# One gather per pair of batches, its sum taken by TensorE, and the first tail's stores on ScalarE's queue

### What is the reference?

```python
for _ in range(NB):
    logits = _rms(x, norm_pre_w) @ compete_w.T + compete_b
    vals, idx = jax.lax.top_k(jnp.swapaxes(logits, 1, 2), K)
    wgt = jax.nn.softmax(vals, axis=-1)
    wx = x @ write_w.T + write_b
    gathered = jnp.take_along_axis(wx[:, None], idx[..., None], axis=2)
    written = jnp.einsum('bsk,bskd->bsd', wgt, gathered)
    ws = _rms(ws + written, norm_post_w)
    q = (x @ wq.T + bq).reshape(B, L, H, hd)
    kk = (ws @ wk.T + bk).reshape(B, S, H, hd)
    vv = (ws @ wv.T + bv).reshape(B, S, H, hd)
    att = jax.nn.softmax(jnp.einsum('blhd,bshd->bhls', q, kk) * scale, axis=-1)
    ctx = jnp.einsum('bhls,bshd->blhd', att, vv).reshape(B, L, D)
    x = _rms(x + ctx @ out_proj_w.T + out_proj_b, norm_post_w)
```

### What was edited?

A pair's four ranks are now on 128 partitions (2 batches x 4 ranks x 16 slots), with the logits repeated for every rank, so that one indirect transfer brings 128 whole rows. A matrix `wsel` holds the softmax weights at the places of the slots, and eight matmuls with the gathered rows as the stationary operand sum and turn them at once. `sum_rows` is gone from VectorE, and the copies of constants for it go to the kernel's start. In head 1 VectorE takes `written(0)` ahead of the second pair's top rows, and TensorE takes four pieces of the values ahead of the second pair's columns. ScalarE issues tail 0's two stores; before, SyncE issued them on the queue of the loads. TensorE has six matmuls on the identity ahead of its first work.

```diff
         def gather_rows(pool, t, pr):
-            for k in range(K):
-                pool.indirect_dma_start(out=rowsG[k][h, :], out_offset=None, in_=xn_d[t][0:2 * T * (2 * pr + 2), :],
-                                        in_offset=bass.IndirectOffsetOnAxis(ap=gidx[pr][0:64, k:k + 1], axis=0))\
-                    .then_inc(rows_in[k], 16)
-        def sum_rows(dve, t, pr, k):
...
+            rows = xn_d[t].rearrange("(r h) c -> r (h c)", h=2)
+            pool.indirect_dma_start(out=rowsG[pr], out_offset=None, in_=rows[0:T * (2 * pr + 2), :],
+                                    in_offset=bass.IndirectOffsetOnAxis(ap=gidx[pr][:, 0:1], axis=0))\
+                .then_inc(rows_in[pr], 16)
...
             def pe_columns(pe, pr):
-                pe.wait_ge(xb_ok, 2 * K * t + K * pr + K)
-                for j in range(4):
-                    last = nc.tensor.transpose(psX[pr][:, j * P:(j + 1) * P], Xb[:, j * P:(j + 1) * P], ident[:])
+                pe.wait_ge(w4_ok, 4 * (2 * t + pr) + 4)
+                pe.wait_ge(rows_in[pr], 16 * (t + 1))
+                for c in range(NC):
+                    last = nc.tensor.matmul(psX[pr][:, 32 * c:32 * c + 32], rowsG[pr][:, c * P:(c + 1) * P], wsel[pr][:],
+                                            start=True, stop=True, skip_group_check=True)
                 last.then_inc(xbt_ps, 1)
...
-                values(0, 0, 2)
+                values(0, 0, 4)
                 pe_columns(pe, 1)
-                values(0, 2, 4)
+                values(0, 4, 6)
                 keys_turned(0)
                 pe_write(pe, 1, 0, NC)
-                values(0, 4, 6)
+                values(0, 6, 7)
                 written(1)
-                values(0, 6, NC)
+                values(0, 7, NC)
...
             def dve_program(dve, logit):
-                top_rows(dve, t, 1, logit)
-                top_index(dve, t, 1, logit)
...
-                written(0)
-                for k in range(K):
-                    if k == 0:
-                        dve.wait_ge(xbt_ps, 1)
-                    sum_rows(dve, t, 1, k)
+                if t == 0:
+                    top_rows(dve, t, 1, logit)
+                    top_index(dve, t, 1, logit)
+                    written(0)
+                    top_weights(dve, t, 1)
+                    written_columns(0)
+                else:
+                    written(0)
+                    top_rows(dve, t, 1, logit)
+                    written_columns(0)
+                    top_index(dve, t, 1, logit)
+                    top_weights(dve, t, 1)
+                workspace(0)
...
+                    for _ in range(6):
+                        nc.tensor.matmul(ps_nat[:, 0:512], ident[:],
...
+                    nexth.pe_columns(pe, 0)
                     pe.wait_ge(lg_ev, B)
-                    pe.wait_ge(hc_dup, 3)
+                    pe.wait_ge(hc_rows, 3)
                     fold_logits(fold_ps)
-                    nexth.pe_columns(pe, 0)
                     nexth.pe_write(pe, 0, 0, NC)
...
                     def store(m, p):
-                        if first:
-                            wait(sp, x1_ok, m + 1)
-                            sp.dma_start(xn_tiles[1][m, :, :], x1s[p]).then_inc(xn_out[1][m // 16][p], 16)
-                            wait(sp, xt_ev, m + 1 if m < NT - 1 else NT + 1)
-                            sp.dma_start(x1T_d[m, :, :], x1T if m < NT - 1 else y).then_inc(x1T_out, 16)
...
-                        if first and m in (29, 30):
-                            for k in (2 * m - 58, 2 * m - 57):
-                                sum_rows(dve, 1, 0, k)
+                        if first and m == 29:
+                            nexth.dve_bias(dve)
...
                     def next_square(m, p):
...
                         nc.scalar.activation(junk, x1s[p], ACT.Square, accum_out=stat2[p][:, 0:1]).then_inc(ssq2_ok, 1)
+                        act.dma_start(xn_tiles[1][m, :, :], x1s[p]).then_inc(xn_out[1][m // 16][p], 16)
...
+                    def store_columns(m):
+                        wait(act, xt_ev, m + 1 if m < NT - 1 else NT + 1)
+                        act.dma_start(x1T_d[m, :, :], x1T if m < NT - 1 else y).then_inc(x1T_out, 16)
```

More of the change, by code:

```diff
@@ L68, in build @@
         xn_d = [nc.dram_tensor(f"x{t}_natural_scratch", [2 * B * T, C // 2], fp32).ap() for t in range(2)]
-        rows_in = [sem(f"rows_in_{k}") for k in range(K)]
+        rows_in = [sem(f"rows_in_{pr}") for pr in range(2)]
         xn_out = [[[sem(f"x{t}_natural_out_{pr}_{p}") for p in range(2)] for pr in range(2)] for t in range(2)]
-        fold_ps, top_ok, idx_ok, sel_ok, e4_ok, w4_ok, xb_ok = (
-            sem(v) for v in ("fold_ps", "top", "index", "sel", "e4", "w4", "Xb"))
+        fold_ps, top_ok, idx_ok, sel_ok, e4_ok, w4_ok = (
+            sem(v) for v in ("fold_ps", "top", "index", "sel", "e4", "w4"))
         ident = sb("ident", [P, P])
@@ L79, in build @@
         sumsq_w = sb("sumsq_w", [P, 32])
-        fold = sb("fold", [P, 2, S])
-        dup = sb("dup", [P, Q, 2, S])
+        fold = sb("fold", [P, S])
+        dup = sb("dup", [P, Q, K * S])
+        kmask = sb("kmask", [P, K])
+        wmask = sb("wmask", [P, 2, S])
+        wsel = [sb(f"wsel_{pr}", [P, 2 * S]) for pr in range(2)]
         tiny = sb("tiny", [P, 4])
@@ L91, in build @@
         nprec = sb("nprec", [P, NC])
-        top8 = sb("top8", [P, 16])
+        top8 = sb("top8", [P, 24])
         idx8 = sb("idx8", [P, 8], mybir.dt.uint32)
-        gidx = [sb(f"gidx_{pr}", [64, K], mybir.dt.uint32) for pr in range(2)]
+        gidx = [sb(f"gidx_{pr}", [P, 1], mybir.dt.uint32) for pr in range(2)]
         base = sb("base", [P, 2])
@@ L112, in build @@
         npq, sumq, npb = cut(48256, 256), cut(48512, P), cut(50688, C)
-        rowsG = [cut(48640 + 512 * k, 512) for k in range(K)]
-        Xb = sb("Xb", [P, 512])
+        rowsG = [cut(48640 + C * pr, C) for pr in range(2)]
         weights = {"wr": (wr_T, [W0[:, 1024 * a:1024 * a + 1024] for a in range(8)]),
@@ L146, in build @@
         c_act = sem("const_act")
-        hc_base, hc_dup, hc_in = (sem(f"head_const_{v}") for v in ("base", "dup", "in"))
+        hc_base, hc_rows, hc_in = (sem(f"head_const_{v}") for v in ("base", "rows", "in"))
         condb = cut1(16384, B * TD)
@@ L202, in constants_dve @@
             step(nc.vector.memset(sumsq_w[:], 1.0))
+            head_constants_dve(dve)
             dve.wait_ge(cin, 10 * 16)
@@ L223, in head_constants_dve @@
         def head_constants_dve(dve):
[L224 to L232, removed]
+            dve.wait_ge(c_id, 3)
+            nc.vector.tensor_reduce(base[:, 0:1], ident[:, 64:P], AXX, ALU.add).then_inc(hc_base, 1)
+            nc.vector.tensor_reduce(kmask[:], ident[:].rearrange("p (b k s) -> p k b s", b=2, k=K), AXXY, ALU.add)\
+                .then_inc(hc_rows, 1)
+            nc.vector.tensor_reduce(wmask[:], ident[:].rearrange("p (b k s) -> p b s k", b=2, k=K), AXX, ALU.add)\
+                .then_inc(hc_rows, 1)
+            nc.vector.tensor_copy(dup[:].rearrange("p q (k s) -> p q k s", k=K),
+                                  ident[:].rearrange("p (q o r) -> p q o r", q=Q, o=1)[:, :, :, 0:S]
+                                  .broadcast_to([P, Q, K, S])).then_inc(hc_rows, 1)
             nc.vector.tensor_reduce(sumq[:, 0:32], ident[:].rearrange("p (q r) -> p r q", q=Q), AXX, ALU.add)\
                 .then_inc(hc_base, 1)
-            dve.wait_ge(hc_base, B + 2)
+            dve.wait_ge(hc_base, 2)
+            for pr in (1, 0):
+                nc.vector.tensor_scalar(base[:, pr:pr + 1], base[:, 0:1], float(T), 2.0 * T * pr + 0.25, ALU.mult,
+                                        ALU.add).then_inc(hc_rows, 1)
+                dve.wait_ge(hc_rows, 5 - pr)
             nc.vector.tensor_copy(sumq[:, 32:P].rearrange("p (q r) -> p q r", q=Q - 1),
                                   sumq[:, 0:32].rearrange("p (o r) -> p o r", o=1).broadcast_to([P, Q - 1, 32]))\
-                .then_inc(hc_dup, 1)
+                .then_inc(hc_rows, 1)
         def constants_act(act):
@@ L277, in fold_logits @@
             for q in range(Q):
-                for b in (2, 3):
-                    last = nc.tensor.matmul(fold_to[32 * b:32 * b + 32, q * TQ:(q + 1) * TQ], dup[:, q, :, :],
-                                            lgacc[:, b, :], start=True, stop=True, skip_group_check=True)
+                for b in range(2):
+                    last = nc.tensor.matmul(fold_to[64 * b:64 * b + 64, q * TQ:(q + 1) * TQ], dup[:, q, :],
+                                            lgacc[:, 2 + b, :], start=True, stop=True, skip_group_check=True)
@@ L296, in top_index @@
             dve.wait_ge(top_ok, 4 * t + 2 * pr + 1)
-            nc.vector.max_index(idx8[h, :], top8[h, 0:8], logit[h, :]).then_inc(top_ok, 1)
+            nc.vector.max_index(idx8[:], top8[:, 0:8], logit).then_inc(top_ok, 1)
             dve.wait_ge(top_ok, 4 * t + 2 * pr + 2)
[L299 to L302, removed]
```

(110 more changed lines are left out.)

62 lines of the change are left out of this document (22 added, 40 removed).

### What does the profiler show before the change?

One profiled execution on the slowest core, in us unless ns is written; L12 is line 12 of the kernel. 1 busy time (PEld: TensorE's weight loads), 2 busy tenths in 40 slices (PEclk: granted clock), 3 DMA queues, 4 the chain that ended last, 5 costly groups with the idle time before them and its releaser, 6 DMA issues. The chain is left out here.

```text
span 1018.7 us, 15572 instructions
## 1 busy us (share of the span) xinstructions
PE 970.3 (95%) x5296; PEld 568.3 (56%) x5296; DVE 729.2 (72%) x1049; ACT 587.7 (58%) x993; POOL 427.9 (42%) x189
## 2 busy tenths in 40 slices
PE   2999999999999989999999999999799999999995
PEld 1444444444444435766667666666476666666662
DVE  6999999999999984455555555565534666766666
ACT  3888888888888842545555555565414323233332
POOL 8999999999999831000000000010100233323231
PEclk9999999999999999999999999999899999999998
DMA  4577767768867447769988889995386798888886
GB/s 162 178 227 255 246 217 257 249 215 262 254 214 230 138 130 262 228 190 258 301 292 295 292 288 301 348 287 175 134 335 208 231 322 294 304 287 295 296 294 213
DMA packets 130514, 253.72 MB, mean 249 GB/s; under 512 B 10577, under 2 KB 77009, under 8 KB 130449
## 3 DMA queue, kind: packets, MB, share of 16 engines
q1 hardware_dynamic: 129680, 250.77, 74.5%
q0 software_dynamic: 768, 2.10, 0.8%
HBM read 164.48 MB, written 83.89 MB: 244 GB/s over the span
## 5 line engine op out<-in xcount | busy, mean ns | idle before, releaser
L1189 PE MATMUL bank<-work 128*128 128x256 f32 (+1 forms) x992 | 237.0, 382 | 0.6 <-PEq L754 0.3
L1232 PE MATMUL bank<-work 128*128 128x512 f32 (+1 forms) x504 | 228.4, 596 | 2.6 <-DVE work L1325 2.6
L990 PE MATMUL bank<-work,ident 128*128 128x512 f32 x384 | 188.6, 614 | 20.4 <-DVE work L877 19.1
L1189 PEld LDWEIGHTS bank<-work 128*128 128x128 f32 x992 | 181.3, 190 | 35.4 <-issue 16.2
L1232 PEld LDWEIGHTS bank<-work 128*128 128x128 f32 x504 | 96.2, 191 | 97.8 <-issue 94.7
L1547 POOL TENSOR_TENSOR work<-work 128x1024 f32<-128x1024 f32 x30 | 70.7, 2357 | 186.4 <-DVE work L1378 186.4
L327 POOL DMA_INDIRECT work<-x_natural_scratch,gidx x16 | 14.8, 928 | 301.8 <-DVE gidx L301 298.2
L1300 DVE TENSOR_TENSOR work<-bank,sbias 128x256 f32<-128x256 f32 x64 | 27.1, 424 | 143.8 <-PE bank L1189 138.4
L990 PEld LDWEIGHTS bank<-work,ident 128*128 128x128 f32 x384 | 65.9, 191 | 105.8 <-issue 78.2
L990 PE MATMUL bank<-work 128*128 128x511 f32 x256 | 120.4, 593 | 0.0
L869 DVE SCALAR_TENSOR_TENSOR work<-work,decay 128x512 f32<-128x512 f32 x128 | 98.8, 830 | 0.0
(11 more groups left out here) (167 smaller groups left out, 1376.7 us busy)
## 6 DMA issues: line engine op xcount, KB each, us to landing
x_natural_scratch<-work SPq DMA_DIRECT2D x64, 512.0 KB, 5.1
work<-x_natural_scratch SPq DMA_DIRECT2D x64, 512.0 KB, 5.1
work<-in_kT SPq DMA_DIRECT2D x32, 512.0 KB, 3.8
work<-in_xT SPq DMA_DIRECT2D x32, 512.0 KB, 3.9
x0T_scratch<-work SPq DMA_DIRECT2D x32, 512.0 KB, 3.3
work<-x0T_scratch SPq DMA_DIRECT2D x32, 512.0 KB, 6.2
x1T_scratch<-work SPq DMA_DIRECT2D x32, 512.0 KB, 3.1
work<-x1T_scratch SPq DMA_DIRECT2D x32, 512.0 KB, 6.0
```

The lines of the kernel that those rows point to most:

```text
L990: return nc.tensor.matmul(ps[:, at:at + n], w, v, start=start, stop=not start, skip_group_check=True)
L1189: last = nc.tensor.matmul(ps_s[p], xTb[p][:, c, :], Amat[:, i, :, c * 32:c * 32 + 32], start=(c == 0), stop=(c == NC - 1))
L1232: last = nc.tensor.matmul(ps_o[:, cols], attT[:, k * P:(k + 1) * P], Bmat[k][:, i, cols], start=(k == 0), stop=(k == 1), skip_group_check= ...
```

### What were the times without the change?

| what | value |
|---|---|
| time, median of 3 (lowest to highest) | 1020.41 us (1019.72 to 1021.09) |
| the profiled execution's own time | 1020.55 us |
| its span | 1018.7 us |
| TensorE (PE) busy | 970.3 us, 95% of the span |
| VectorE (DVE) busy | 729.2 us, 72% |
| ScalarE (ACT) busy | 587.7 us, 58% |
| GpSimd (POOL) busy | 427.9 us, 42% |
| TensorE's share in 700 to 735 us | 27.03 of 35.00 us, granted clock 0.91 |
| TensorE's share in 372 to 395 us | 19.37 of 23.00 us, granted clock 1.00 |
| TensorE's share in 440 to 700 us | 260.00 of 260.00 us, granted clock 1.00 |
| four transposes of a pair's sum | 0.66 us |
| 80 matmuls of a projection at full clock | 4.52 us |
| 8 matmuls of a tail's output product at full clock | 3.43 to 3.67 us |

### What did the forecast say?

The prediction took TensorE to bound the kernel, so only the heads could pay: head 1 -4.5 us and head 0 -0.5, sum -5.0, giving 1015.4 us, range 1011.5 to 1018.8 (chance of faster 0.82).

### Faster or slower?

New time over old: 0.9962, so close to no change.

The changed kernel takes 1016.31 us (median of 8 runs, 1015.30 to 1018.17); the kernel before took 1020.07 us beside it (8 runs, 1018.65 to 1022.81). The ratio is 0.9962, with a 95% interval of 0.9952 to 0.9972: 3.8 us faster. The profiled run is the quickest of the eight, 1015.3 us with a span of 1013.2 us, so its span shows 5.5 us where the medians show 3.8; the places are read from the trace, the sizes from the medians.

The account below looks back on a forecast made before the run.

Parts of the forecast that it names:

- The forecast's first step: TensorE bounds the kernel, busy throughout tail 0 and idle only at the start and in the two heads; only heads can pay.
- The wait of 1.94 us ahead of the last tile's output product and the half-rate product behind it: Head 1, at 710.87: without the row sums on VectorE, both come back, -1.9 us for the wait and -1.8 for the product.
- The wait of 4.18 us ahead of the turn of the write's sum: Head 1, at 731.25: with that sum first on VectorE, about 0.5 us, plus 0.6 for a top-row search: -3.1 us.
- The clock behind the write's turn: Head 1: the keys after the write's turn take 6.11 us against 4.52 at full clock; -1.6 us expected.
- The summing matmuls: Eight matmuls, 16 passes of about 0.113 us, cost 1.8 us for the 0.66 of four transposes: +2.4 us for both pairs.
- A wait of 1.5 us for the second pair's gather: Head 1: the second pair's single gather starts late after the reordering on VectorE; a wait of 1.5 us allowed.
- Head 0, 0.5 us shorter: Head 0: the write starts near 376.8 instead of 378.54, -1.7 us, less 1.2 for the second pair's columns: -0.5.
- The warming matmuls change nothing: Kernel's start: the warming matmuls bring nothing, as the granted clock is already full there.
- The stores on ScalarE as the way to slower: Tail 0: store issues up to 1.57 us each; 0.3 us per tile over 30 tiles gives 1024 us; slower, chance 0.07.

### Why was the prediction right, and where its reasons were not?

The forecast was 1015.4 us, 5.0 us faster, from shorter waits of TensorE in head 1. The time came out 3.8 us faster, and head 1 is indeed where it was gained: it took 67.81 us in the trace where it took 72.61, 4.8 us shorter against a forecast of 4.5. The main cause is that two idle stretches of TensorE there, of 1.94 and 4.18 us, fell to nothing and 0.60 us, and that the second pair's rows come in one gather, early enough for TensorE's earlier start. With that gather cut in four (and three more short index operations on VectorE), all else as changed, head 1 took 73.05 us and its whole gain was gone; head 0 became 8.4 us longer, and the kernel took 1028.7 us.

The forecast's first step, that TensorE idles only at the start and in the heads, overlooked the program's end, where it is busy for 7.85 of the last 18.7 us before the change; the change doesn't touch that. The terms, one by one:

- The wait of 1.94 us ahead of the last tile's output product and the half-rate product behind it, both to come back: right in size (no wait, 5.37 to 3.68 us), wrong in cause. The forecast put the late residual sum down to the row sums on VectorE. VectorE was idle for 1.39 us ahead of that sum, on a load that SyncE issued only at 705.23, behind a wait for the last scores and four loads of the write bias. The changed kernel sends the bias at tile 25, long before. That alone, on top of the new order in the kernel before and with the row sums still on VectorE, cut the wait from 2.02 to 0.45 us and the ratio from 1.0011 to 0.9991, about 2 us. The wait's releaser on TensorE was VectorE; one step further back, on VectorE's own row, stood the DMA. The half-rate product is not a fixed part of it: behind the wait of 2.02 us the product took 3.67 us.
- The wait of 4.18 us ahead of the turn of the write's sum to shrink to 0.5, with 0.6 us ahead of the keys: right, 0.60 and 0.53. But it was reckoned as a gain of the order alone, and it isn't: the order alone in the kernel before measured 1022.7 us against 1021.1, because a wait of 3.81 us arose ahead of the second pair's transposes, behind four gathers issued over 4.9 us. With the single gather the order is worth about 1.5 us: the changed kernel with the old order took 1018.3 us, and the wait there was 3.09 us.
- The clock behind the write's turn, 1.6 us: this did not come. The keys and values take 6.95 us where head 0 takes 5.39 for the same 96, so 1.56 us are still lost, as 1.59 were before (6.11 for 4.52). The shorter wait wasn't enough: the granted clock of 724.9 to 733.2 us is 0.79, so part of the work runs at 1.2 GHz instead of 2.4. At the tail's end there are other waits of 0.31, 0.16 and 0.55 us; which of them the clock followed isn't shown. With the stores back on SyncE the same 96 took 8.13 us behind waits of 0.60 and 0.33 us, so this loss differs by over 1 us from trace to trace. The Trainium skill, in TensorE: Matmul & The Clock Gate, "Part 1: The HAM clock gate", says that the clock has these two levels and follows how busy the engine has been; the trace agrees, with 1.00 in head 0 and 0.79 here.
- The summing matmuls, 1.8 us for 0.66: right, 1.88 to 1.97 us, so 2.6 us for head 1's two pairs.
- A wait of 1.5 us for the second pair's gather: there was none. It was issued at 728.24, and TensorE came to it at 733.24 with the rows there. This and the clock that didn't come back cancel out, so that head 1's sum is as near as it is in part by luck.
- Head 0, 0.5 us shorter: wrong, it is 0.86 longer, and this is the step that failed with nothing to make up for it; its 1.4 us are about what the forecast of 5.0 us was too high by. Reckoned from the end of stage 1 the write starts 1.05 us earlier, not 1.7, since TensorE waits 0.72 us for the rows. Behind it the forecast counted only the second pair's sum (1.2 us, measured 1.31); 0.18 us more wait ahead of the keys, and 0.4 us ahead of and behind the second pair's turn, where one piece of the values covers what two had covered, came on top.
- The warming matmuls change nothing, as the granted clock is already full: the reason was wrong. The first four matmuls of the kernel before took 3.75 us at a granted clock shown as 1.00; after the change they take 1.98. Stage 1 ends only 0.36 us earlier in the profiled runs of the two kernels; over all eight profiled kernels it ends at 370.22 to 370.49 us in the four with the warming, and at 370.85 to 371.78 in the four without. So the new start is worth 0.4 to 1.6 us in these traces, which the forecast put at nothing. Copies of constants moved to the start too, and what the warming alone is worth wasn't tried.
- The stores on ScalarE as the way to slower: they cost nothing, and they gave nothing either. With them back on SyncE the kernel took 1016.5 us, with them on ScalarE 1016.3.

What stays open: three reorderings in the kernel before (the write's sum first, the bias early, four pieces of the values ahead of the second pair) gave half the gain without the new gather (1019.2 us, ratio 0.9980). The other half belongs to the single gather, the sum on TensorE and the start together: in the traces head 1 is 3.7 us shorter with them (67.81 us, 71.49 with the reorderings alone), stage 1 1.1 us shorter and head 0 0.6 us longer. One gather with the sum left on VectorE wasn't tried, so what the gather gives without the summing matmuls is not shown.

### What carries over to other kernels?

Follow a wait back past its first releaser: the engine that released TensorE was itself waiting for a load held up in another engine's program order. Moving a late operand forward pays only as far as the next operand on that engine is ready, so reorder and shorten the next transfer together. And look for half-rate work behind a wait of TensorE: it can cost more than the wait (4.8 us behind 3.1 us more of wait in head 0, with four gathers), but it doesn't follow every wait, so read it from the trace.

### What was not expected of the hardware?

An indirect transfer's time on GpSimd hardly depends on its rows: 0.94 us for 128 rows of 4 KB, 0.90 us for 64 rows of 2 KB, 0.86 us for 32 rows of 4 KB. Some took up to 1.16. Four of them stand about 1.2 us apart. From issue to landing the medians are 4.5, 3.0 and 3.8 us in the same order, so the last of four, issued 3.6 us behind the first, lands later than one whole gather.

The view by windows showed a granted clock of 1.00 in 18 to 22 us of the kernel before, while its first matmuls took nearly twice their later time. The first line is of the kernel before, the second fence of the changed one:

```profile
18.02 3.75 PE L990 MATMUL bank<-work,ident 128*128 128x512 f32 x4 [18.02 <-DVE work L877]
```

```profile
17.89 1.98 PE L993 MATMUL bank<-work,ident 128*128 128x512 f32 x4 [1.64 <-DVE work L884]
```

The granted clock of a stretch in which the engine has just started is therefore to be held against the length of its own matmuls.
